# Attention pooling with layer norm: two rows of each tile turned and scored by TensorE, another order of the tail, and two-part loads in the last round

**Profile.** How to read it: one execution, slowest core, us unless ns; L and a number is a source line. 1 busy time by engine, 2 the same in 40 slices (tenths; PEclk the granted TensorE clock), 3 DMA queues, 4 the chain that set the end, 5 groups by cost and what they waited for, 6 DMA issues and landing times.

```text
span 143.8 us, 5804 instructions
## 1 busy us (share of the span) xinstructions
PE 68.2 (47%) x1704; PEld 58.1 (40%) x1704; DVE 125.4 (87%) x1146; ACT 105.3 (73%) x666; POOL 116.8 (81%) x110
## 2 busy tenths in 40 slices
PE   3050005842458544419544446585443445859590
PEld 2020004631447444307444444574333334748570
DVE  1479998969999698899999898999999989999744
ACT  2375676986878488967878787979888787976470
POOL 7617669969999699699999999999999999999200
PEclk9999999999965899995999998579999996599999
DMA  4999999999999999999999999999999999930002
GB/s 105 427 431 424 430 419 435 420 424 420 435 423 413 426 418 430 418 423 427 424 421 427 418 427 431 424 424 431 424 431 420 435 413 413 404 123 3 0 5 73
DMA packets 6088, 52.89 MB, mean 368 GB/s; under 512 B 693, under 2 KB 1336, under 8 KB 2360
## 3 DMA queue, kind: packets, MB, share of 16 engines
q1 hardware_dynamic: 6016, 52.69, 88.0%
q10 hardware_dynamic: 56, 0.00, 0.0%
HBM read 52.43 MB, written 0.26 MB: 367 GB/s over the span
## 4 chain that ended last, share of the span: by engine, by line
DMA 42%; POOL 18%; ACT 11%; issue 10%; DVE 8%; PE 6%; SPq 2%; POOLq 0%; DVEq 0%; ACTq 0%
DMA x_slot<-r_padded_embeddings_dram 42%; POOL pool_prods L281 13%; ACT pool_prods L321 8%; PE partial_ps L428 6%; POOL weights L291 5%; DVE dve_prods L491 5%; SPq L225 2%; ACT probs L330 2%; ACT L390 1%; DVE result L550 1%; DVE scores L491 1%; ACT std L390 0%; DVE stats L533 0%; DVE scaled L540 0%; DVE rstd L545 0%
## 5 line engine op out<-in xcount | busy, mean ns | idle before, releaser
L491 DVE CUSTOM_DVE_ANT_0 dve_prods<-x_slot,vec_ps 128x128 f32<-128x128 f32 x515 | 113.8, 280 | 10.4 <-DMA x_slot<-r_padded_embeddings_dram 9.6
L321 ACT ACTIVATE pool_prods<-pool_prods 128x128 f32<-128x128 f32 x285 | 84.1, 297 | 27.6 <-POOL pool_prods L281 27.6
L281 POOL TENSOR_TENSOR pool_prods<-x_slot,w_rep 128x640 f32<-128x640 f32 (+2 forms) x63 | 88.3, 1423 | 16.3 <-DMA x_slot<-r_padded_embeddings_dram 16.0
L428 PE MATMUL partial_ps<-x_slot,weights 128*32 128x128 f32 x1600 | 63.1, 301 | 62.1 <-POOL weights L291 62.1
L428 PEld LDWEIGHTS partial_ps<-x_slot,weights 128*32 128x32 f32 x1600 | 52.7, 120 | 70.4 <-POOL weights L291 67.2
L321 ACT ACTIVATION_READ_ACCUMULATOR pool_prods<-pool_prods 128x1 f32 x285 | 53.5, 188 | 0.0
L491 DVE DVE_READ_ACCUMULATOR2_ANT scores<- 128x1 f32 x515 | 42.7, 83 | 0.0
L291 POOL TENSOR_TENSOR weights<-probs,sel 128x400 f32<-128x400 f32 x31 | 27.0, 870 | 1.6 <-ACT probs L330 1.5
L330 ACT ACTIVATE probs<-masked,neg_max 128x25 f32<-128x25 f32 x32 | 9.7, 303 | 0.2
L448 PE MATMUL raw_ps<-partial,fold 128*32 128x128 f32 x32 | 7.2, 311 | 2.3 <-ACT partial L345 2.3
L330 ACT ACTIVATION_READ_ACCUMULATOR probs<-masked,neg_max 128x1 f32 x32 | 6.0, 187 | 0.0
(11 more groups left out here) (45 smaller groups left out, 24.7 us busy)
## 6 DMA issues: line engine op xcount, KB each, us to landing
x_slot<-r_padded_embeddings_dram SPq DMA_DIRECT2D x29, 1600.0 KB, 13.7
x_slot<-r_padded_embeddings_dram SPq DMA_DIRECT2D x3, 512.0 KB, 6.0
x_slot<-r_padded_embeddings_dram SPq DMA_DIRECT2D x2, 576.0 KB, 8.2
x_slot<-r_padded_embeddings_dram SPq DMA_DIRECT2D x1, 832.0 KB, 13.4
x_slot<-r_padded_embeddings_dram SPq DMA_DIRECT2D x1, 768.0 KB, 11.7
x_slot<-r_padded_embeddings_dram SPq DMA_DIRECT2D x1, 320.0 KB, 12.5
x_slot<-r_padded_embeddings_dram SPq DMA_DIRECT2D x1, 192.0 KB, 12.5
out_dram<-result SPq DMA_DIRECT2D x1, 192.0 KB, 2.1
```

Of the source, the lines that this page charges most:

```text
L281: pool.tensor_tensor(pool_prods[:, i % 2, lo - POOL_FIRST:hi - POOL_FIRST, :], xs[i % SLOTS][:, lo:hi, :], w_rep[:, :].unsqueeze(1).to_bro ...
L321: done = act.activation(prods, prods, ACT.Copy, accum_out=scores[:, i % BUFS, j:j + 1])
L428: done = pe.matmul(into[PB * q:PB * (q + 1), 0:D], weights[:, b, j, :], xs[i % SLOTS][:, j, :], start=(m < GROUPS), stop=(m >= 2 * ROWS - ...
L491: done = dve.tensor_tensor_reduce(dve_prods[:, i % 2, n, :], xs[i % SLOTS][:, j, :], w_ps, 1.0, 0.0, ALU.mult, ALU.add, scores[:, i % BUFS ...
```

**Old kernel.**

| | us |
|---|---|
| median of 3 runs (145.37 to 145.54) | 145.43 |
| the profiled execution's own time | 145.48 |
| its span in the profile | 143.8 |
| VectorE busy | 125.4 (87%) |
| GpSimd busy | 116.8 (81%) |
| ScalarE busy | 105.3 (73%) |
| TensorE matmul busy | 68.2 (47%) |
| HBM read over the span | 52.43 MB |

**Reference program.**

```python
scores = jnp.einsum('bld,d->bl', padded_embeddings, w_att) + b_att[0]
mask = jnp.arange(L)[None, :] < lengths[:, None]
scores = jnp.where(mask, scores, -jnp.inf)
attn = jax.nn.softmax(scores, axis=-1)
pooled = jnp.einsum('bld,bl->bd', padded_embeddings, attn)
mu = jnp.mean(pooled, axis=-1, keepdims=True)
var = jnp.var(pooled, axis=-1, keepdims=True)
normed = (pooled - mu) * jax.lax.rsqrt(var + LN_EPS)
return normed * ln_gamma + ln_beta
# padded_embeddings (512, 200, 128) f32, lengths (512,)
```

**Modification.** Rows 10 and 11 of each tile are scored by TensorE: it turns each of the two 128x128 blocks by a matmul with the identity into PSUM, ScalarE copies a pair's four blocks to SBUF in one instruction, TensorE multiplies each by w as a column into one column of scores, and ScalarE copies these beside the others. GpSimd and ScalarE have 8 rows instead of 9, VectorE 15 instead of 16 (in the last tile they have 6 as before, in two parts, and VectorE 17 instead of 19). The mask waits for these scores too. TensorE's step for tile i turns the rows of tile i, scores them, and then sums tile i-3. All tiles of the last round but the last come in two loads (12 and 13 rows); in the rounds before, the second semaphore of a slot is credited ahead, by sem_inc. The mean and variance of the first three rounds are kept with raw, and VectorE's centring of them during the rounds is gone; at the end ScalarE norms them in three instructions by a shift and a scale, and GpSimd multiplies by gamma and adds beta in two instructions over the three rounds. In the tail GpSimd spreads the weights of tiles 28 and 29 ahead of the products of tile 31, and ScalarE takes the last exponential ahead of its copy of the sums of tiles 28 and 29.

The diff, without the declarations, the new landing semaphores and the wait of the stores:

```diff
     FIRST_LOADS = ((0, 8), (8, 17), (17, ROWS))
     LOADS = ((0, ROWS),)
+
     LATE_LOADS = ((0, 12), (12, ROWS))
-    LAST_LOADS = ((0, 9), (9, 17), (17, 22), (22, ROWS))
-    POOL_PARTS = ((3, 8), (8, 12))
-    LAST_POOL_PARTS = ((3, 9),)
-    POOL_FIRST, POOL_ROWS = 3, 9
+    LAST_LOADS = ((0, 12), (12, 18), (18, 22), (22, ROWS))
+    POOL_PARTS = ((2, 6), (6, 10))
+    LAST_POOL_PARTS = ((2, 5), (5, 8))
+    POOL_FIRST, POOL_ROWS = 2, 8
+
+    PE_ROWS = (10, 11)
+    TURNED = len(PE_ROWS)
...
     def is_late(g, i):
-        return isinstance(g, int) and tile(g, i) == LAST - 1
+        return g == LAST_ROUND if isinstance(g, int) else i >= SLOTS
...
+        return [j for j in range(ROWS) if not parts[0][0] <= j < parts[-1][1] and j not in PE_ROWS]
...
         def wait_landed(eng, g, i, k):
-            eng.wait_ge(landed_of(g, i, k), 16 * (g + i // SLOTS + 1) if k == 0 else 16)
+            if k == 0:
+                eng.wait_ge(landed_of(g, i, k), 16 * (g + i // SLOTS + 1))
+            elif isinstance(g, int):
+                eng.wait_ge(landed_of(g, i, k), 16)
+            else:
+                eng.wait_ge(landed_of(g, i, k), 16 * (g // (LAST_ROUND - 1) + 1))
...
                 pool.wait_ge(probs_ready, tile(g, i) + 1)
-                if since(g, i, BUFS):
-                    pool.wait_ge(tiles_summed, tile(g, i) - BUFS + 1)
+                if since(g, i, BUFS - 1):
+                    pool.wait_ge(tiles_summed, tile(g, i) - BUFS + 2)
                 pool.tensor_tensor(
                     weights[:, b, :, half * TB:(half + 1) * TB],
                     probs[:, b, :].unsqueeze(2).to_broadcast([P, ROWS, TB]),
@@ -300,11 +327,21 @@
                 multiply(g, i)
                 if since(g, i, 3) and not is_last(g, i):
                     spread(g, i - 3)
-                if is_late(g, i) or is_last(g, i):
+                if isinstance(g, int) and tile(g, i) == LAST - 1:
                     spread(g, i - 2)
+                    spread(g, i - 1)
 
             each_tile(pool, step)
             spread(LAST_ROUND, SLOTS - 2)
+
+
+            done = slice(0, LAST_ROUND)
+            pool.wait_ge(normed_ready, LAST_ROUND)
+            pool.tensor_tensor(scaled[:, done, :], normed[:, done, :],
+                               gamma_rep.unsqueeze(1).to_broadcast([P, LAST_ROUND, D]), ALU.mult).then_inc(scaled_ready, 1)
+            pool.wait_ge(scaled_ready, 1)
+            pool.tensor_tensor(result[:, done, :], scaled[:, done, :],
+                               beta_rep.unsqueeze(1).to_broadcast([P, LAST_ROUND, D]), ALU.add).then_inc(result_ready, 1)
 
         @block.scalar
         def _(act):
@@ -315,6 +352,7 @@
             act.dma_start(rows_in[:, 3 * D:3 * D + 1], row_vector(b_att)).then_inc(rest_landed, 16)
             act.wait_ge(w_ps_ready, 1)
             act.copy(w_rep[:, :], z_ps[:, 0:D]).then_inc(w_rep_ready, 1)
+            act.copy(w_col[:, :], z_ps[:, 3 * D + 1:3 * D + 2]).then_inc(w_col_ready, 1)
 
             def sum_row(g, i, j):
                 prods = pool_prods[:, i % 2, j - POOL_FIRST, :]
@@ -335,9 +373,23 @@
                 act.wait_ge(is_pad_ready, 1)
                 act.activation(penalty, is_pad[:, :, :], ACT.Identity, bias=b_rep, scale=MASKED).then_inc(penalty_ready, 1)
 
-            def copy_raw(g):
-                act.wait_ge(stats_ready, g + 1)
+            def keep_round(g):
+                act.wait_ge(mean_var_ready, g + 1)
+                act.copy(of_round(moments_kept, g), mean_var[:, :]).then_inc(moments_kept_ready, 1)
                 act.copy(of_round(raw, g), raw_ps[:, 0:D]).then_inc(raw_copied, 1)
+
+
+            def move_turned(c, g, i, n):
+                h = i % 2 * TURNED
+                act.wait_ge(rows_turned, tile(g, i) + n)
+                act.copy(x_turned[:, h:h + n * TURNED, :].rearrange("d r p -> d (r p)"),
+                         turned_ps[:, h * P:(h + n * TURNED) * P]).then_inc(turned_moved, 1)
+
+            def copy_scores(c, g, i, n):
+                b, h = i % BUFS, i % 2 * TURNED
+                act.wait_ge(turned_scored, c + 1)
+                act.copy(scores[:, b:b + n, PE_ROWS[0]:PE_ROWS[0] + TURNED],
+                         turned_ps[:, h:h + n * TURNED].rearrange("p (t r) -> p t r", t=n)).then_inc(pe_scores, 1)
 
             def copy_partial(g, i):
                 half = i // 2 % 2
@@ -350,8 +402,12 @@
                                scale=LN_EPS ** 0.5).then_inc(eps_z2_ready, 1)
 
             def step(g, i):
+                if is_last(g, i):
+                    copy_partial(g, i - 5)
                 if since(g, i, BUFS):
                     act.wait_ge(masked_ready, pair_of(g, i) - 1)
+                single = isinstance(g, int) and pair_of(g, i) == LAST_PAIR
+                turned = (LAST_PAIR + i % 2, g, i, 1) if single else (pair_of(g, i), g, i - 1, 2)
                 for n, (lo, hi) in enumerate(pool_parts_of(g, i)):
                     act.wait_ge(prods_ready, 2 * tile(g, i) + n + 1)
                     for j in range(lo, hi):
@@ -359,6 +415,8 @@
                     if n == 0 and is_first(g, i):
                         act.wait_ge(rest_ps_ready, 1)
                         act.copy(rest_rep[:, :], z_ps[:, D:3 * D + 1]).then_inc(rest_rep_ready, 1)
+                    if n == 0 and (i % 2 == 1 or single):
+                        move_turned(*turned)
                     if n == 0 and is_last(g, i):
                         exponentials(g, i - 1, LAST_PAIR)
                     elif n == 0 and since(g, i, 2) and i % 2 == 0:
@@ -366,17 +424,18 @@
                         exponentials(g, i - 1, pair_of(g, i) - 1)
                     elif n == 0 and since(g, i, 5) and i % 2 == 1:
                         copy_partial(g, i - 5)
+                if i % 2 == 1 or single:
+                    copy_scores(*turned)
                 if is_first(g, i):
                     add_penalty()
                 if since(g, i, SLOTS) and i % SLOTS == 3:
                     square_z(g + i // SLOTS - 1)
-                if since(g, i, SLOTS) and i % SLOTS == 4:
-                    copy_raw(g + i // SLOTS - 1)
+                if since(g, i, SLOTS) and i % SLOTS == 5:
+                    keep_round(g + i // SLOTS - 1)
 
             each_tile(act, step)
-            copy_partial(LAST_ROUND, SLOTS - 6)
+            exponentials(LAST_ROUND, SLOTS - 1, LAST_PAIR + 1)
             copy_partial(LAST_ROUND, SLOTS - 4)
-            exponentials(LAST_ROUND, SLOTS - 1, LAST_PAIR + 1)
 
             def deviation(g):
                 act.wait_ge(eps_z2_ready, g + 1)
@@ -385,25 +444,33 @@
                     act.wait_ge(mean_var_ready, ROUNDS)
                     variance = mean_var[:, 1:2]
                 else:
-                    act.wait_ge(var_ready, g + 1)
-                    variance = var[:, g:g + 1]
+                    act.wait_ge(moments_kept_ready, g + 1)
+                    variance = moments_kept[:, g, 1:2]
                 act.activation(std[:, g:g + 1], variance, ACT.Sqrt,
                                bias=eps_z2[:, g:g + 1]).then_inc(std_ready, 1)
 
             for g in range(LAST_ROUND):
                 deviation(g)
             square_z(LAST_ROUND)
+            act.wait_ge(shift_ready, 1)
+            for g in range(LAST_ROUND):
+                act.wait_ge(raw_copied, g + 1)
+                act.activation(normed[:, g, :], raw[:, g, :], ACT.Identity, bias=shift[:, g:g + 1],
+                               scale=rstd[:, g:g + 1]).then_inc(normed_ready, 1)
             copy_partial(LAST_ROUND, SLOTS - 2)
             deviation(LAST_ROUND)
 
         @block.tensor
         def _(pe):
+            for i in range(HEAD):
+                pe.sem_inc(x_rest_landed[i], 16)
             pe.wait_ge(ones_made, 1)
             pe.wait_ge(w_landed, 16)
             pe.matmul(z_ps[:, 0:D], ones[:, :], rows_in[:, 0:D], start=True, stop=True)
+            pe.matmul(z_ps[:, 3 * D + 1:3 * D + 2], rows_in[:, 0:D], ones[:, 0:1], start=True, stop=True)
             pe.matmul(w_ps, ones[:, :], rows_in[:, 0:D], start=True, stop=True).then_inc(w_ps_ready, 1)
             pe.wait_ge(rest_landed, 3 * 16)
-            pe.wait_ge(w_rep_ready, 1)
+            pe.wait_ge(w_col_ready, 1)
             pe.matmul(z_ps[:, D:3 * D + 1], ones[:, :], rows_in[:, D:3 * D + 1],
                       start=True, stop=True).then_inc(rest_ps_ready, 1)
             pe.wait_ge(consts_made, 4)
@@ -448,7 +515,26 @@
                 pe.matmul(raw_ps[PB * q:PB * (q + 1), 0:D], fold[:, :], partial[:, i // 2 % 2, :],
                           start=True, stop=True).then_inc(raw_summed, 1)
 
-            def step(g, i):
+            def turn_rows(g, i):
+                half = i % 2
+                if half == 0 and since(g, i, 2):
+                    pe.wait_ge(pe_scores, pair_of(g, i))
+                if is_last(g, i):
+                    pe.wait_ge(pe_scores, LAST_PAIR + 1)
+                wait_landed(pe, g, i, load_with(g, i, PE_ROWS[-1]))
```

(95 more changed lines are left out.)

**Estimate beforehand.** Loads were taken to bound the kernel until about 127 us, then the tail's chain; the last copy at about 137.6 instead of 139.53 us, with 4.3 us behind it unchanged, gave 1.9 us less: 143.5 us, range 142.4 to 144.9.

**Effect.** The edit cost 2.8% of the run time.

The changed kernel takes 149.63 us (149.26 to 150.0, 4 runs), the kernel before 145.49 us (145.37 to 145.73, 4 runs). The ratio is 1.0283, with a 95% interval of 1.0253 to 1.0313: 4.1 us slower, where 1.9 us faster was forecast. The profiled execution took 150.0 us, and its span is 148.2 us, 4.4 us more than the 143.8 of before.

The account below looks back on a forecast made before the run.

Parts of the forecast that it names:

- The loads set the pace until about 127 us, and the change can only shorten what comes behind.: Whole kernel: loads run at 427 GB/s between 90 and 110 us; only the 17 us behind the loads can shrink.
- VectorE is some 3 us behind the data, and one row less in each tile takes that lag away.: VectorE, all tiles: at about 0.22 us a row, one row less, two in the last tile, removes some 3 us lag.
- The last exponential comes 3 us earlier, bounded by GpSimd's products of the last tile.: Tail: last exponential at 133.5 to 134 us instead of 136.86, bounded by GpSimd's products after two more spreads, not VectorE.
- TensorE sums tile 28 only after the last tile's turned rows are moved, then four tiles end to end, to about 137 us.: TensorE's tail: four sums at about 1.6 us each; last copy of sums at about 137.6 us instead of 139.53.
- The normings add 1.3 us on ScalarE.: ScalarE, between last exponential and last copy: tiles 28 and 29's copy, three normings and shift wait add an estimated 1.3 us.
- The 4.3 us behind the last copy stay.: Kernel's end: the time behind the last copy of sums stays 4.3 us, so the kernel gains 1.9 us.
- Slower it ends at 146.7 us, if the exponential stays where it was.: Slower case: late products or turned rows keep the exponential at 136.9 us, only normings remain; slower by over 0.2%, chance 0.09.

**Why the prediction was wrong.**

The kernel became 4.1 us slower (145.49 to 149.63 us), and nearly all of it arises in the last 19 us: the sum of tile 27 still started at 129.62 us, and at 129.55 before. The main cause is the place of one group of instructions in TensorE's queue. TensorE works through its instructions in the order of the program, and for the last tile the scores of the turned rows stand ahead of the sums of tiles 28 and 29. These scores need ScalarE's copy of the turned rows, which is queued behind ScalarE's sums of GpSimd's products of that tile. So the sum of tile 28 began at 134.56 us, 3.4 us later than the 131.16 of before, although GpSimd had its weights spread by 131.5 (129.86 + 1.69 for those of two tiles). The last sum ended 2.65 us later than before, at 142.14 instead of 139.49; 1.3 us of that are the slower clock in which the sum of tile 28 ran behind the pause (see the last section).

Without any turned rows, the rest of the change kept, the kernel took 146.38 us, 3.25 us less. The second cause is serial work on ScalarE ahead of the last copy of sums, which put that copy 1.05 us behind the last sum, and the stores behind it, 0.74 us more than before: with the normalisation alone put back, the kernel took 147.95 us, 1.7 us less (four runs, 146.51 to 148.16).

The causes stand in each other's way, as the last copy waits for whichever comes last: with only the sums of tiles 28 and 29 moved ahead of the last scores it took 148.41 us (1.2 less), and with the normalisation put back too 146.26 us (3.4 less). So the ranking comes from the trace (2.65 us against 1.05 + 0.74) and not from these two edits: two sums ahead of the scores themselves delay the last exponential by 0.8 us. With the turned rows kept, the normalisation as before, GpSimd's old order and only the sum of tile 28 ahead of the scores, it took 145.29 us (ten runs, five around 144.7 and five from 145.8 up), 2.7 us less than with the normalisation alone put back, and a ratio of 0.9971 (0.9934 to 1.0008) to the kernel before. So what made the kernel slower is where the turned rows stand, together with GpSimd's order, and not that they are there. They aren't free: with nothing turned the last sum ended at 138.05 us, here at 138.77.

Point by point:

- *The loads set the pace until about 127 us, and the change can only shorten what comes behind.* The place was right: what changed, changed there. But the loads don't end at 127 us: only their rate falls there. In the kernel before, the last load was issued at 117.5 us and took 12.5 us, to 130.0; in the changed one the last took 14.5 us from 116.4, to 130.9.
- *VectorE is some 3 us behind the data, and one row less in each tile takes that lag away.* This is the step that failed first, and no row gave its 3 us. VectorE was busy 99% between 90 and 110 us, and I took a full engine for a late one. In the kernel before it still had to wait 0.41 us for a load, until 118.35 us. In the changed kernel it waited 0.67 us for the second part of tile 30, until 126.99 us. So there was no lag of 3 us to take away. VectorE took up the last tile at 130.21 us and had done so at 130.16 before: what it saved ahead of that went mostly into waiting for loads. Its last score ended at 134.27 us (133.99 + 0.28) instead of 134.65, by the two rows fewer in the last tile: 0.4 us, not 3.
- *The last exponential comes 3 us earlier, bounded by GpSimd's products of the last tile.* It came at 136.48 us, 0.38 earlier. GpSimd was the bound, as said, but its products started at 131.51 us, where the kernel before had them start at 130.43, as two spreads went ahead of them, which had waited 1.48 us for the exponentials of tiles 28 and 29. In the kernel with the second spread behind the products, those started at 130.48 us and the last exponential came at 135.90. The forecast also had no term for what lies between: from the end of the products to the exponential it is 3.0 us (133.46 to 136.48), ScalarE's sums and copies and then VectorE's five steps.
- *TensorE sums tile 28 only after the last tile's turned rows are moved, then four tiles end to end, to about 137 us.* The mechanism was right, and it is the main cause, but its start was mis-sized by 4 us. Four sums of 1.6 us that end at 137 begin at 130.6; they began at 134.56, because the copy of the turned rows came only at 133.50, behind GpSimd's products of the last tile and ScalarE's sums of them. They ended at 142.14 us. I also took 1.6 us for each of them; the first took 2.98, at a granted clock of 0.57 between 134 and 138 us.
- *The normings add 1.3 us on ScalarE.* They were priced by copies of 0.27 us, and each takes 0.48 (the three, which overlap, 1.26), behind 0.39 of waiting for the shift. From the copy of tiles 28 and 29 to the last copy it is 3.85 us (139.34 to 143.19). From that copy to the last one it was nearly the same, 3.83 us, in the kernel with nothing turned (135.91 to 139.74), where it waited for nobody. I placed that copy right behind the exponential, but it waited 2.45 us for TensorE, and the whole of ScalarE's queue waited with it. The Trainium skill has this price: "ScalarE: Activation LUTs", in its section "What ACT_TABLE_LOAD costs", gives 186 ns plus 0.833 ns for each element for an activation, and about 93 ns for each operand that is a pointer to a column; an estimate from these figures for a norming with two such operands and 128 elements is 479 ns. The trace agrees, with a median of 478 ns.
- *The 4.3 us behind the last copy stay.* They became 5.0, mostly by the stores: GpSimd's last instruction ended 0.14 us before VectorE's last result (145.42 and 145.56), so the two stores were issued back to back, and the last one 0.34 us after its result instead of 0.03. With the normalisation put back, it was 4.2 us again.
- *Slower it ends at 146.7 us, if the exponential stays where it was.* The exponential did nearly stay, and it took 149.63. This case priced only the normings and left out that the sums would then stand behind the scores, 2.65 us.

**What to carry to other kernels.**

Before you add work that waits on other engines to an in-order queue, list what stands behind it, and ask of each whether it could have run during the wait: here it cost next to nothing in the steady rounds (the sum of tile 27 started 0.07 us later), and in the last tile the last sum ended 2.65 us later. Place it between two pieces of work that are ready: here one sum ahead was the best of the three tried, at 145.29 us with the normalisation as before, against 147.95 with none and 146.26 with two, though GpSimd's order was changed along with it. An engine that is busy all the time isn't therefore late: compare when it takes up a tile with when that tile has landed, before you count its savings as time. One wait for a load, such as the 0.41 us at 118.35 us here, shows that it has caught up. Independent work at the end, such as the normalisation of finished rounds, belongs behind the last link of the chain or on an engine that isn't in it.

**What the runs showed that I had not expected.**

- *The clock.* In the changed kernel TensorE stood 1.82 us ahead of the last scores, and the granted clock between 134 and 138 us was 0.57, so mostly at the lower of its two levels, 1.2 and 2.4 GHz (1.00 until 134 us, then 0.50 from 134.5 to 137.5), at a cost of 1.3 us for one tile's sum. With the normalisation put back, TensorE stood 1.60 us, and the sum that took 2.75 us was that of tile 29. With no pause there, in the kernel with the sums of tiles 28 and 29 first, all sums of the tail took 1.4 to 1.7 us. But in the changed kernel with one load for each of tiles 24 to 29 (148.53 us) TensorE stood 1.38 us and lost nothing, and the kernel before had 0.55 between 120 and 127 us, where it cost nothing, as the sums had time. The Trainium skill says in "TensorE: Matmul & The Clock Gate", in the section "What's actually happening", that the throttled state is the default and activity releases it. The durations agree: in the changed kernel the first sum, at 24.90 us, took 3.19 us and the next 1.61, although the clock row of the profile reads 1.00 there. Which pause brings the clock down was not isolated.
- *Loads in two parts.* Between 90 and 110 us the loads ran at 417 to 419 GB/s in all six kernels with two-part loads in the last round (the changed one and the one with nothing turned among them), and at 427 and 428 in the kernel before and in the one with one load a tile. Parts of 6.1 and 6.7 KB in a partition instead of 12.8 KB cost 2% of the rate, and the last part landed at 130.9 us instead of 130.0.
- *TensorE had room.* The turned rows raise its busy time between 90 and 110 us from 10.49 to about 16 us of 20, and the sum of tile 27, four tiles from the end, still starts within 0.1 us of before. In the last tile the same work does stand in the way.
